# Spreading the requests for double-homed expert weights over steps, and rewriting three single-homed pieces in bf16 ahead

**Profile.** How to read it: one execution, slowest core, us unless ns; L and a number is a source line. 1 busy time by engine, 2 the same in 40 slices (tenths; PEclk the granted TensorE clock), 3 DMA queues, 4 the chain that set the end, 5 groups by cost and what they waited for, 6 DMA issues and landing times.

```text
span 2354.4 us, 31536 instructions; the slowest of 8 cores (2246.6 to 2354.4 us)
## 1 busy us (share of the span) xinstructions
PE 1950.7 (83%) x9788; PEld 886.7 (38%) x9788; DVE 942.9 (40%) x2298; ACT 413.8 (18%) x472; POOL 722.7 (31%) x803
## 2 busy tenths in 40 slices
PE   4999999999999888883687787777877788778885
PEld 1444444444444433331233333333433333334442
DVE  0000178878654666664133232232323233323333
ACT  1111111112111222221011111111111111111111
POOL 1111000000100001112455444454554455445552
PEclk9999999999999999996799898999987898989998
DMA  9999822106774889973837938978796979883310
GB/s 151 159 170 170 143 37 42 30 9 103 127 130 92 193 153 147 175 129 89 153 111 151 186 104 169 199 175 172 193 201 168 239 189 198 218 196 114 121 42 19
DMA packets 118489, 327.84 MB, mean 139 GB/s; under 512 B 68800, under 2 KB 68800, under 8 KB 89408
## 3 DMA queue, kind: packets, MB, share of 16 engines
q0 software_dynamic: 105088, 243.71, 55.6%
q1 hardware_dynamic: 13248, 82.13, 12.0%
HBM read 1219.17 MB, written 106.25 MB: 563 GB/s over the span
## 4 chain that ended last, share of the span: by engine, by line
PE 45%; DMA 22%; another core or an unknown queue 10%; issue 9%; DVE 6%; POOL 4%; ACT 2%; DVEq 1%; POOLq 0%; ACTq 0%; SPq 0%
PE ps L541 24%; DMA twoS<-wc,widx 7%; PE ps L711 7%; DMA one<-wc,widx 6%; PE ps L708 6%; PE ps L663 5%; DMA ring<-wqT 3%; DMA xT<-xfm 2%; POOL twoS L422 2%; DMA twoS<-wc 1%; DMA row<-x1rows,aidxS 1%; DVE row L1035 1%; POOL one L422 1%; ACT row L851 1%
## 5 line engine op out<-in xcount | busy, mean ns | idle before, releaser
L541 PE MATMUL ps<-xT,ring 128*128 128x512 bf16 x3072 | 671.7, 380 | 44.1 <-DMA ring<-wqT 32.5
L541 PEld LDWEIGHTS ps<-xT,ring 128*128 128x128 bf16 x3072 | 298.9, 98 | 409.2 <-issue 56.4
L711 PE MATMUL ps<-twoS,rt 128*128 x1248 | 313.9, 411 | 92.8 <-DMA twoS<-wc,widx 53.0
L422 POOL DMA_INDIRECT twoS<-wc,widx x266 | 266.1, 1001 | 360.3 <-PE ps L711 204.7
L708 PE MATMUL ps<-one,rt 128*128 128x512 bf16 x1248 | 318.1, 413 | 16.7 <-DMA one<-wc,widx 11.1
L663 PE MATMUL ps<-wo,quS 128*128 128x512 bf16 x1024 | 253.8, 409 | 5.6 <-DVE row L1035 4.6
L711 PE MATMUL ps<-twoS,gt 128*128 x936 | 232.0, 401 | 29.8 <-ACT gt L871 17.0
L422 POOL DMA_INDIRECT one<-wc,widx x190 | 189.4, 997 | 161.6 <-PE ps L708 60.9
L711 PEld LDWEIGHTS ps<-twoS,rt 128*128 128x128 bf16 x1248 | 128.8, 103 | 272.1 <-issue 150.8
L1328 DVE SCALAR_TENSOR_TENSOR ga<-ps,stU,si 128x512 bf16<-128x512 f32 x78 | 58.5, 750 | 369.1 <-ACT si L861 257.3
L708 PEld LDWEIGHTS ps<-one,rt 128*128 128x128 bf16 x1248 | 128.5, 105 | 184.3 <-issue 69.3
(11 more groups left out here) (186 smaller groups left out, 1557.4 us busy)
## 6 DMA issues: line engine op xcount, KB each, us to landing
x1rows<-row SPq DMA_DIRECT2D x54, 1024.0 KB, 9.2
ring<-xpre POOLq DMA_DIRECT2D x48, 512.0 KB, 15.4
ring<-wgT POOLq DMA_DIRECT2D x32, 512.0 KB, 5.2
row<-xtok SPq DMA_DIRECT2D x16, 1024.0 KB, 10.1
twoS<-wc POOLq DMA_DIRECT2D x11, 1024.0 KB
xT<-xfm POOLq DMA_DIRECT2D x4, 2048.0 KB, 48.4
ring<-wqT POOLq DMA_DIRECT2D x16, 512.0 KB, 15.9
ring<-wvT POOLq DMA_DIRECT2D x16, 512.0 KB, 7.3
```

Of the source, the lines that this page charges most:

```text
L422: en.indirect_dma_start(out=dst, out_offset=None, in_=wc_d[c], in_offset=bass.IndirectOffsetOnAxis(ap=idx[:, s:s + 1], axis=0), bounds_che ...
L541: mm = en.matmul(out=ps[bank][:], lhsT=ring[slot_of(i)][:, kt * P:(kt + 1) * P], rhs=xTS[c][:, kt, :], start=(kt == 0), stop=(kt == KT - 1))
L711: mm = en.matmul(out=out, lhsT=left, rhs=two8[:, far[0], b:b + 1024].bitcast(BF16), start=start, stop=stop)
```

**Starting point.**

| what | value |
|---|---|
| median of 3 runs | 2397.12 us (2376.76 to 2552.23) |
| profiled execution, its time | 2355.96 us |
| its span, core 7 (the slowest) | 2354.4 us |
| spans of the 8 cores | 2246.6 to 2354.4 us |
| TensorE busy | 1950.7 us (83%) |
| VectorE busy | 942.9 us (40%) |
| GpSimd's DMA queue | 243.71 MB moved, 55.6% of 16 engines |
| chain that ended last | PE 45%, DMA 22% |

**Computes.**

```python
def _L0_ffn_ref(hidden_states, Wg, W1, W2, W3, bias):
    x = hidden_states.reshape(-1, hidden_dim)
    router_logits = x @ Wg.T
    routing_weights = jax.nn.sigmoid(router_logits.astype(jnp.float32))
    _, top_k_index = jax.lax.top_k(routing_weights + bias, 2)
    ...
    h1 = jnp.einsum('th,efh->tef', x, W1)      # E = 8, FFN = 1024, H = 2048
    h3 = jnp.einsum('th,efh->tef', x, W3)
    g = jax.nn.silu(h1) * h3 * expert_w[:, :, None]
    out = jnp.einsum('tef,ehf->th', g, W2)

x = _layernorm(x + _L0_attn_ref(x, ...))
x = _layernorm(x + _L0_ffn_ref(x, ...))
```

**Patch.** The pieces with two homes were asked for in two groups (0 to 3, and 9 to 11) in the first two steps of the expert before. Now they form four groups (0 and 1; 2 and 3; 9 and 10; 11), placed up to two or three steps later, and two groups that share a placement go to steps of opposite parity. Each group has its own table of row numbers, worked out by VectorE ahead of the loop. Some of the loads for the second expert move ahead of the loop. Pieces 4, 5 and 6 of experts 1 to 7 are copied from DRAM to DRAM in bf16 during the products with Wv and Wg (21 copies of 1 MB written), and the loop loads them from the copy.

```diff
-SOON, LATE = (0, 1, 2, 3), (9, 10, 11)
-TWO, ONE = SOON + LATE, (4, 5, 6, 7, 8)
+GROUPS = (((0, 1), 2, 0), ((2, 3), 2, 1), ((9, 10), 3, 0), ((11,), 3, 1))
+GROUP = {c: i for i, (pieces, _, _) in enumerate(GROUPS) for c in pieces}
+TWO, ONE = (9, 10, 11, 0, 1, 2, 3), (4, 5, 6, 7, 8)
+CONV = (4, 5, 6)
...
+    wb_d = {c: dt(f"wb{c}", [(E - 1) * P, CL], BF16, kind="Internal").ap() for c in CONV}
...
+    def written(c, s):
+        return (s + GROUPS[GROUP[c]][2]) % 2
     def asked(c, h, s):
-        if c in SOON:
-            return int(h == 0 or s > 0) + len(range(h, s, 2))
-        return int(h == 0) + len(range(1 - h, s, 2))
+        early = int(h == 0) + int(h == 1 and s > 0 and GROUPS[GROUP[c]][2] == 0)
+        return early + sum(written(c, k) == h for k in range(s))
...
+        conv = [(c, e) for e in range(1, E) for c in CONV]
+        def convert(k):
+            c, e = conv[k]
+            en.dma_start(out=wb_d[c][(e - 1) * P:e * P, :],
+                         in_=wc_d[c][e * P:(e + 1) * P, :]).then_inc(d_conv, 16)
         for mt in range(NH):
             fill(ITEM_V + mt, wv_d[mt])
+            convert(mt)
...
                 fill(ITEM_G + hf * NH + mt, wg_d[mt])
+                if hf == 0 and NH + mt < len(conv):
+                    convert(NH + mt)
...
+            if c in CONV:
+                src, idx, last = wb_d[c], widxS[5], last_wb
             en.indirect_dma_start(
-                out=dst, out_offset=None, in_=wc_d[c],
+                out=dst, out_offset=None, in_=src,
...
-        for c in SOON:
+        for c in TWO[3:]:
             first(c)
...
-                first((ONE + LATE)[tb // 2])
+                first((ONE + TWO)[tb // 2])
...
+                first(11)
+                second(0)
+                second(1)
...
-        first(LATE[2])
         for s in range(2, 4):
             records(s)
-        en.wait_ge(v_fin, 5)
+        second(9)
+        second(10)
+        en.wait_ge(v_fin, NF)
+        en.wait_ge(d_conv, 16 * len(conv))
...
-            if s == 0:
-                for c in SOON:
-                    en.dma_start(out=twoS[:, 1, home(c):home(c) + CL],
-                                 in_=wc_d[c][P:2 * P, :]).then_inc(d_two[c][1], 16)
...
+        for i in (0, 2):
+            b = 16 + 4 * i
+            en.tensor_scalar(out=bf7S[:], in0=n8S[:, 0:7], scalar1=-1.0,
+                             scalar2=float(GROUPS[i][1]), op0=ALU.add, op1=ALU.min).then_inc(v_fc, 1)
+            en.scalar_tensor_tensor(out=m7S[:], in0=fp8S[:, 0:7], scalar=-1.0, in1=bf7S[:],
+                                    op0=ALU.add, op1=ALU.add).then_inc(v_fc, 1)
...
-        for i in range(3):
+        for i in range(5):
```

More of the change, by code:

```diff
@@ L200, in build @@
     ridxS = small("ridxS", [P, STEPS], U32)
-    widxS = [small(f"widx{i}", [P, STEPS], U32) for i in range(3)]
+    widxS = [small(f"widx{i}", [P, STEPS], U32) for i in range(6)]
+    NF = 2 + len(widxS)
     parS = small("parS", [P, 2], U32)
@@ L214, in build @@
     bf7S = small("bf7S", [P, 7], F32)
-    la7S = [small(f"la7S{i}", [P, 7], F32) for i in range(3)]
+    la7S = [small(f"la7S{i}", [P, 7], F32) for i in range(5)]
+    m7S = small("m7S", [P, 7], F32)
     pi39S = small("pi39S", [P, 40], I32)
@@ L231, in build @@
     d_ring = [S(f"d_ring{i}") for i in range(NRING)]
-    d_wo = S("d_wo")
+    d_wo, d_conv = S("d_wo"), S("d_conv")
     d_res = [S(f"d_res{i}") for i in range(3)]
@@ L292, in home @@
     def home(c):
-        return (LATE + SOON).index(c) * CL
+        return TWO.index(c) * CL
+    def written(c, s):
+        return (s + GROUPS[GROUP[c]][2]) % 2
     def asked(c, h, s):
-        if c in SOON:
-            return int(h == 0 or s > 0) + len(range(h, s, 2))
-        return int(h == 0) + len(range(1 - h, s, 2))
+        early = int(h == 0) + int(h == 1 and s > 0 and GROUPS[GROUP[c]][2] == 0)
+        return early + sum(written(c, k) == h for k in range(s))
     def sp(en):
@@ L339, in pool @@
         last_w, last_rec = en.to_reg(E * P - 1), en.to_reg(TROWS - 1)
+        last_wb = en.to_reg((E - 1) * P - 1)
         last_tok = en.to_reg(TC - 1)
@@ L415, in piece @@
             en.wait_ge(p_c[c], s + 1)
+            src, last = wc_d[c], last_w
             if c in ONE:
@@ L418, in piece, with second @@
             else:
-                h = s % 2 if c in SOON else (s + 1) % 2
+                h = written(c, s)
                 dst, sem = twoS[:, h, home(c):home(c) + CL], d_two[c][h]
-                idx = widxS[1 if c in SOON else 2]
+                idx = widxS[1 + GROUP[c]]
+            if c in CONV:
+                src, idx, last = wb_d[c], widxS[5], last_wb
             en.indirect_dma_start(
-                out=dst, out_offset=None, in_=wc_d[c],
+                out=dst, out_offset=None, in_=src,
                 in_offset=bass.IndirectOffsetOnAxis(ap=idx[:, s:s + 1], axis=0),
-                bounds_check=last_w, oob_is_err=False).then_inc(sem, 16)
+                bounds_check=last, oob_is_err=False).then_inc(sem, 16)
+        def second(c):
+            en.dma_start(out=twoS[:, 1, home(c):home(c) + CL],
+                         in_=wc_d[c][P:2 * P, :]).then_inc(d_two[c][1], 16)
         def records(s):
@@ L1247, in dve @@
                          op=ALU.subtract).then_inc(v_fc, 1)
[L1248 to L1266, removed]
-        for i in range(3):
-            fin(24 + 3 * i)
+        for i in (0, 2):
+            b = 16 + 4 * i
+            assert GROUPS[i][1] == GROUPS[i + 1][1] and GROUPS[i][2] == 0 and GROUPS[i + 1][2] == 1
+            en.tensor_scalar(out=bf7S[:], in0=n8S[:, 0:7], scalar1=-1.0,
+                             scalar2=float(GROUPS[i][1]), op0=ALU.add, op1=ALU.min).then_inc(v_fc, 1)
+            fin(b + 1)
+            en.scalar_tensor_tensor(out=m7S[:], in0=fp8S[:, 0:7], scalar=-1.0, in1=bf7S[:],
+                                    op0=ALU.add, op1=ALU.add).then_inc(v_fc, 1)
+            fin(b + 2)
+            en.tensor_tensor(out=bi7S[:], in0=m7S[:], in1=od7S[:], op=ALU.add).then_inc(v_fc, 1)
+            fin(b + 3)
+            en.tensor_scalar(out=bi7S[:], in0=bi7S[:], scalar1=1, scalar2=None,
+                             op0=ALU.bitwise_and).then_inc(v_fc, 1)
+            fin(b + 4)
+            en.tensor_copy(out=bf7S[:], in_=bi7S[:]).then_inc(v_fc, 1)
+            fin(b + 5)
+            en.memset(la7S[1 + i][:, 0:1], -1.0).then_inc(v_fc, 1)
+            en.tensor_tensor(out=la7S[1 + i][:, 1:7], in0=m7S[:, 1:7], in1=bf7S[:, 1:7],
+                             op=ALU.add).then_inc(v_fc, 1)
+            en.scalar_tensor_tensor(out=la7S[2 + i][:], in0=m7S[:], scalar=1.0, in1=bf7S[:],
+                                    op0=ALU.add, op1=ALU.subtract).then_inc(v_fc, 1)
+            fin(b + 8)
@@ L1269, in dve @@
+        for i in range(5):
+            b = 32 + 3 * i
+            fin(b)
             en.tensor_tensor(out=ge3S[:], in0=io3S[:],
@@ L1271, in dve @@
                              op=ALU.is_equal).then_inc(v_fc, 1)
-            fin(25 + 3 * i)
+            fin(b + 1)
             en.tensor_tensor(out=gm3S[:], in0=ge3S[:],
@@ L1275, in dve @@
                              op=ALU.mult).then_inc(v_fc, 1)
-            fin(26 + 3 * i)
+            fin(b + 2)
             en.wait_ge(v_fin, 2 + i if i else 1)
             en.tensor_reduce(out=r39S[:], in_=gm3S[:], op=ALU.add, axis=AX.X).then_inc(v_fc, 1)
-            fin(27 + 3 * i)
+            fin(b + 3)
             en.tensor_scalar(out=widxS[i][:], in0=r39S[:], scalar1=pS[:, 0:1],
                              scalar2=float(SKIP), op0=ALU.add, op1=ALU.add).then_inc(v_fin, 1)
+        en.wait_ge(v_fin, 3)
+        en.tensor_scalar(out=widxS[5][:], in0=widxS[0][:], scalar1=-float(P), scalar2=None,
+                         op0=ALU.add).then_inc(v_fin, 1)
         def row_of(s):
@@ L1330, in gate @@
                                     op0=ALU.mult, op1=ALU.mult).then_inc(v_done, 1)
-        en.wait_ge(v_fc, 33)
+        en.wait_ge(v_fc, 47)
         row_of(0)
```

**Effect.** Run time went down by 4.0%.

The change made the kernel 4% faster: the ratio to the kernel before is 0.960, with a 95% interval of 0.956 to 0.964. The median of 10 runs is 2291.06 us (2241.13 to 2380.0), against 2395.75 us (2340.5 to 2552.23) of 10 runs before. That is outside the predicted range of 2305 to 2400 us, and about 95 us of gain where the sum of the prediction had 30 us.

What follows compares the result with a forecast made beforehand. TensorE sets the loop's pace, and its 78 us of weight waits on the slowest core bound the gain. Terms -45 + 10 + 3 + 2 = -30 us, somewhat more taken off for a high median before: 2350 us, range 2305 to 2400.

Steps and rivals of the forecast that it cites:

- a sum of 30 us less: Whole kernel, slowest core: -45 us of weight waits, +10 clock and gate, +3 copies, +2 VectorE work ahead of the loop.
- within 2%: Whole kernel: time ends within 2% of the kernel before, chance 0.53; faster by over 2% 0.37, slower 0.10.
- the base of its sum: Expert loop, slowest core: TensorE waits for weights, 55.3 us double-homed and 22.8 us single-homed, 78 us at most to gain.
- let 45 us go: Expert loop: about 45 of the 78 us of waits for weights go, by spreading pieces and reading bf16 sources.
- The gate waits stay: Expert loop, slowest core: the 70.2 us that TensorE waits behind VectorE's gate are not removed by better loading.
- The clock: Expert loop: a denser TensorE may get less than the granted 0.90; 10 us back, together with longer gate waits.
- one or two double-homed pieces per step: Expert loop: after the change one or two fall in a step, where before five, then three or four, fell due.
- The size of the bf16 part: Where the expert changes: if bf16 halves the time, five single-homed pieces cost 23 us of transfers instead of 33.
- The price of the copies: Ahead of the loop: 21 copies, about 140 us of DMA, fit 164 us free; five among Wg fills cost 3 us.
- Ahead of the loop: VectorE before the loop: some 6.5 us of added work, 4.9 us of it in idle time, so 2 us.

**Why the prediction was wrong.**

The weights of an expert are 12 pieces of 1 MB: 0 to 3 and 9 to 11 have two homes on the chip and are loaded while the expert before is in use, 4 to 8 have one home and are loaded where the expert changes. The forecast was a sum of 30 us less, a median of 2350 us, and "within 2%" as the likeliest outcome; measured was a ratio of 0.960, about 95 us. Two things make the gain, shown by runs that do one alone. Reading three of the five single-homed pieces from bf16 copies took 75 us off the undisturbed core, that is the median core of the die that nothing slows (2261.1 to 2186.1 us). Keeping pieces 0 to 3 out of one common step brings the rest. Asked for together they left the gain over the kernel before on the same chip at 75 us when placed early and at 69 us when placed late; apart it was 100 to 107 us placed early and about 100 us placed late. The prediction named both parts. What failed first is the base of its sum, the waits of the slowest core.

**The base of the sum.** The prediction took the waits for weights on the slowest core, 78 us, as the most that better loading can give. The slowest core lay on a disturbed die, and waits of other names stand there in place of most of the waits for weights: core 7 waited 70 us for VectorE's gate (the product that turns the results of the first weights into the input of the second) and 78 us for weights, while cores 0 to 3 waited 140 to 158 us for weights and at most 18 us for the gate. With the change the weights' part fell from 158 to 79 us on core 3, by as much as the whole base, where the prediction let 45 us go. On core 7 itself it fell by 32 us only. "The gate waits stay" failed for the gate itself: they fell from 70.2 to 14.4 us on core 7, while its waits for ScalarE's copy of the gate's result and those without a named releaser grew from 34 to 81 us. In the same execution cores 4 and 5 had 75.7 and 72.5 us of gate waits, where they had 18.9 and 16.5 us before. All of these go with the die that is slowed in an execution. What causes them was not found: on core 7 VectorE and ScalarE in turn wait for a releaser that the profile only calls remote.

**The clock.** The prediction expected a denser TensorE to be granted less clock and put 10 us on it and on the gate together. It was the other way round: the clock in the loop rose from 0.89 to 0.94 on core 3, and the same products took 34 us less. The timeline of TensorE on core 3 of the kernel before shows how a wait is paid twice. It is the third step of an expert, and the requests of the step before it, for pieces 0 to 3 of the next expert, have not landed:

```profile
1296.75 3.61 PE L711 MATMUL ps<-twoS,gt 128*128 x16 [0.23 <-issue]
1308.10 3.57 PE L711 MATMUL ps<-twoS,rt 128*128 x8 [7.74 <-DMA twoS<-wc,widx]
1314.18 3.57 PE L711 MATMUL ps<-twoS,rt 128*128 x8 [2.50 <-DMA twoS<-wc,widx]
1320.31 3.20 PE L711 MATMUL ps<-twoS,rt 128*128 x8 [2.56 <-DMA twoS<-wc,widx]
1326.45 3.54 PE L711 MATMUL ps<-twoS,rt 128*128 x8 [2.94 <-DMA twoS<-wc,widx]
```

Sixteen products took 3.61 us ahead of the waits, and eight took 3.57 us behind them: TensorE fell from the 2.4 GHz level (granted clock 1.00 from 1296.0 to 1300.3 us) to the 1.2 GHz level and stayed there for most of the time in which each piece came late (0.58 from 1308.1 to 1330.0 us). This step lost 15.7 us to waits and some 7 us more to the clock (13.9 us for the 32 products, against 7.1 us at the high level). The Trainium skill describes the same pattern in "TensorE: Matmul & The Clock Gate", section "HAM oscillation — how this bites in real kernels": waits on DMA between groups of products make each following group start at the lower clock. The trace agrees: each of the four groups of eight took 3.2 to 3.6 us.

**What the waits are for.** The prediction took them for waits for weights that come too late, but TensorE doesn't yet need these. Before the products with a piece it waits for all earlier requests, those into the home that it isn't reading too. The same core goes on with the present expert for one more step, and comes to the next one at 1367.83 us, 60 us after the first of these waits; the waits for that expert's single-homed pieces follow right behind:

```profile
1345.37 7.07 PE L711 MATMUL ps<-twoS,rt 128*128 x32
...
1367.83 7.07 PE L711 MATMUL ps<-twoS,rt 128*128 x32
...
1380.85 3.43 PE L708 MATMUL ps<-one,rt 128*128 128x512 bf16 x8 [2.27 <-DMA one<-wc,widx]
```

So a double-homed piece has one step to land, however early it is asked for. A kernel that waits only for the home in use was not run; whether it would remove these waits without the groups stays open.

**How the groups work.** The prediction argued by how many megabytes fall due in one step, and expected one or two double-homed pieces per step. The changed kernel's own tables still give steps with four: for one of the two parities of an expert's first step, 0, 1, 9 and 10 share a step. That count does not decide. Two runs with the bf16 copies ask for four and for three pieces in the first two steps of an expert. With 0 to 3 in the one and 9 to 11 in the other the gain was 75 us; with 0, 1, 9 and 10 in the one and 2, 3 and 11 in the other it was 100 to 107 us. (They also differ in where the second expert is loaded: in the loop, with 14 to 17 us of waits, or ahead of it, with 13 to 15 us more of waiting for the first rows.) TensorE comes to 0 to 3 one right behind the other at the start of a step, 1.8 us per group of eight products and 7.1 us for all four, while the DMA engines need about 6.7 us for each. It comes to 9 and 10 only near the end of a step, so these have most of another step to land. Summed over the timelines of the undisturbed cores, the waits ahead of pieces 0 to 3 were 86 to 103 us before, 87 to 98 us with the bf16 sources alone, 39 to 53 us with the groups apart and early, and 7 to 13 us with the whole change. With 0 to 3 together and later the kernel lost its gain (69 us against 75 us for the bf16 sources alone), but no execution of it without a disturbance was profiled, so its waits are not shown. Core 3 of the kernel with the groups kept apart and placed early shows one of the smaller stalls that are left (timeline of TensorE; 19 such waits on this core, the longest 4.9 us):

```profile
1252.09 3.61 PE L743 MATMUL ps<-twoS,gt 128*128 x16 [0.24 <-issue]
1255.54 5.34 PE L743 MATMUL ps<-twoS,rt 128*128 x24
1261.71 1.89 PE L743 MATMUL ps<-twoS,rt 128*128 x8 [0.83 <-DMA twoS<-wc,widx]
```

The later place has a price as well: it can put 9 to 11 into the step in which the five single-homed pieces are loaded. With the whole change core 3 waits for pieces 7 and 8, then for two double-homed ones, 9 and 10, behind them (the same view):

```profile
1346.40 3.57 PE L740 MATMUL ps<-one,rt 128*128 128x512 bf16 x8 [4.71 <-DMA one<-wc,widx]
1353.55 3.57 PE L740 MATMUL ps<-one,gt 128*128 128x512 bf16 x8 [3.58 <-DMA one<-wc,widx]
1360.31 2.81 PE L743 MATMUL ps<-twoS,gt 128*128 x8 [3.19 <-DMA twoS<-wc,widx]
...
1367.82 5.30 PE L743 MATMUL ps<-twoS,gt 128*128 x16 [2.85 <-DMA twoS<-wc,widx]
```

**The size of the bf16 part.** That a bf16 source takes about half of the DMA time held: some 3 us less of 6.7 us for a piece, and some 63 us went from the loop. The prediction then let 45 us go for both parts together. Measured, the bf16 part alone gave 75 us. The waits for single-homed pieces fell from 66 to 74 us to 20 to 32 us on undisturbed cores; the clock adds to it (0.92 in the loop on core 5, against 0.89 to 0.91 on the undisturbed cores before).

**The price of the copies.** Three microseconds were allowed. It was nothing that can be measured: with the copies made but unused the undisturbed core took 2212.1 us, without them 2212.6 us. The copies took more DMA time than the estimated 140 us: the window from 300 to 500 us went from a share of 0.18 to 1.00, which is 164 us, and the 200 us behind it from 0.67 to 0.77 on core 3, another 20 us. TensorE is busy for all 200.00 us of the first window and for 194.4 us of the second, as before (core 3 before, then after; length; busy PE, PEld, DVE, ACT, POOL; clock, DMA share, GB/s):

```profile
500.00:700.00 200.00, 194.40 (x876) 87.47 (x875) 132.60 (x101) 40.90 (x61) 17.42 (x33) 0.99 0.67 108
```

```profile
500.00:700.00 200.00, 194.39 (x877) 87.38 (x875) 131.86 (x101) 41.51 (x62) 18.49 (x35) 0.99 0.77 122
```

**Ahead of the loop.** The prediction looked at the added VectorE instructions and put 2 us. The cost was 18 us and lay elsewhere: three loads of weights were put into the GpSimd queue ahead of the first row gathers. With them moved behind the gathers the wait fell from 35 to 16.5 us and the undisturbed core took 2139.7 us instead of 2159.0 us (on another chip), though some 4 to 8 us of waits for double-homed pieces came back in the second step. "DMA: Bandwidth & Descriptors" of the Trainium skill, section "Issuing engines are not separate DMA queues", says that transfers of all issuing engines share the same 16 DMA engines; here both even came from one issuer, and the 18 us are in line with three pieces at the 6.7 us that a piece takes at the 157 GB/s of the weight loads (20 us).

**What to carry to other kernels.**

In a program on several cores, take the wait to be removed from a core that nothing disturbs and not only from the slowest, which may show other waits in its place. Ask of each wait whether the consumer needs what it waits for: a prefetch into the other buffer gains nothing by being early if the consumer's next wait counts it too. When prefetches are spread, ask in which order and how close together the consumer waits for them, and keep apart what it waits for back to back; here that mattered more than how much came in one step. Data that must be converted again and again on its way in is worth converting once in a stretch in which the DMA engines are idle, and a prefetch must not stand in the queue in front of the small transfer that the next stage starts with.

**What the runs showed of the hardware beyond the expected.**

- The DMA engines ran at a share of 1.00 for the 200 us of the copies, and TensorE, whose ring was filled through the same queue, was busy for all 200.00 us; a copy took 75.5 us (median, core 5) from issue to landing.
- What a load onto the chip costs the DMA engines depends on what it reads and not only on what it writes: from a bf16 source the same 1 MB cost about 3 us of all engines less than the 6.7 us from float32. A copy from DRAM to DRAM with the same 2 MB read and 1 MB written cost more, some 9 us (184 us for 21).
- Behind waits of 2.5 to 2.9 us, eight products took 3.2 to 3.6 us where a wait of 7.7 us had come first (core 3 before the change). Behind a single wait of 2.52 us, with a granted clock of 1.00 ahead of it, eight products took 3.42 us too (core 3 with the change, at 1251.71 us; clock 0.53 there).
